# One-hots of the edge pass: from ACT in two operations to Pool in one comparison each

## The diff under test

ACT no longer makes the one-hots. It copies the receivers' numbers of the next four slots to a double-buffered tile `where`, beside the copy of the senders' indices, once every four slots, and before that waits for the one-hots made so far. Pool, after the two gathers of a slot, makes that slot's two one-hots, one `tensor_scalar` with `is_equal` each. Pool runs one slot more at the end, with a one-hot and no gather, since PE transposes one slot ahead.

```diff
-        off = sb("t_off", [P, 2, 2, T])
+        where = sb("t_where", [P, 2, 2 * MAC])
...
         @block.gpsimd
...
-                for h in range(2):
+                for h in range(2 if live(i, u) else 0):
                     col = 2 * (u % MAC) + h
                     nc.gpsimd.indirect_dma_start(
                         kv[:, u % U, h, :], None, kv_d,
                         bass.IndirectOffsetOnAxis(ap=index[:, u // MAC % 2, col:col + 1], axis=0)
                     ).then_inc(landed[u % U], 16)
+                for h in range(2):
+                    col = 2 * (u % MAC) + h
+                    t = nc.gpsimd.tensor_scalar(oh[:, u % U, h, :], iota_t[:], where[:, u // MAC % 2, col:col + 1], None,
+                                                ALU.is_equal)
+                t.then_inc(oh_ready, 1)
...
-            steps(pool, 0, gather)
+            steps(pool, 1, gather)
...
         @block.scalar
...
             def stage(i, u):
-                nc.scalar.copy(index[:, u // MAC % 2, :], slot_src[:, bass.ds((i + u) * 2, 2 * MAC)]
-                               ).then_inc(index_ready, 1)
+                cols = bass.ds((i + u) * 2, 2 * MAC)
+                nc.scalar.copy(where[:, u // MAC % 2, :], slot_dst[:, cols])
+                nc.scalar.copy(index[:, u // MAC % 2, :], slot_src[:, cols]).then_inc(index_ready, 1)
...
-            def hots(i, u):
-                act.wait_ge(off_ready, i + u + 1)
-                if not isinstance(i, int) or i + u >= U:
-                    act.wait_ge(summed, i + u - U + 1)
-                nc.scalar.activation(oh[:, u % U], off[:, u % 2], ACT.Relu, scale=-1.0, bias=1.0).then_inc(oh_ready, 1)
...
                     if not isinstance(i, int) or i + u:
                         act.wait_ge(prod, i + u)
+                        act.wait_ge(oh_ready, i + u)
                     stage(i, u + MAC)
-                if live(i, u + 2):
-                    distances(nc, off, iota_t, slot_dst, i + u + 2, u % 2).then_inc(off_ready, 1)
                 if live(i, u + 1):
                     turn_onehots(i, u + 1)
-                if live(i, u + 2):
-                    hots(i, u + 2)
                 if live(i, u - 5):
                     weigh(i, u - 5)
                     note_shift(i, u - 5)
 
             stage(0, 0)
-            for b in range(2):
-                distances(nc, off, iota_t, slot_dst, b, b).then_inc(off_ready, 1)
-                hots(0, b)
             turn_onehots(0, 0)
```

More of the change, by code:

```diff
@@ L934, in attention @@
         psT = ph.enter_context(nc.psum_tensor("t_psT", [P, 512], F32))
-        (index_ready, turn, off_ready, oh_ready, ohT_psum, ohT_ready, q_ready, prod, reduced, masked, top_ready, topT,
+        (index_ready, turn, oh_ready, ohT_psum, ohT_ready, q_ready, prod, reduced, masked, top_ready, topT,
          here_ready, run_ready, spread, shift_ready, w_ready, msg_ready, summed, added, cleared, noted, half_ready, final_ready) = (
-            sem("t_" + n) for n in ("index_ready", "turn", "off_ready", "oh_ready", "ohT_psum", "ohT_ready", "q_ready",
+            sem("t_" + n) for n in ("index_ready", "turn", "oh_ready", "ohT_psum", "ohT_ready", "q_ready",
                                     "prod", "reduced", "masked", "top_ready", "topT", "here_ready", "run_ready",
```

## What the kernel has to compute

```python
K, Q, V = ((x @ W + b).reshape(-1, 8, 64) for W, b in ((Wk, bk), (Wq, bq), (Wv, bv)))   # x: 3125 x 512
att = einsum('mhd,mhd->mh', Q[receivers], K[senders]) / sqrt(64)
att = exp(att + 3.0 - att.max())
ssum = segment_sum(att, receivers, num_segments=3125)
att = where(ssum[receivers] == 0, 0.0, att / ssum[receivers])
agg = segment_sum(att[..., None] * V[senders], receivers, num_segments=3125)
```

## Baseline

| | before |
|---|---|
| time, median of 3 runs | 4558.7 us (4549.05 to 4573.35) |
| profiled execution | 4568.06 us, span 4566.3 us |
| busy, whole span | PE 82%, DVE 56%, ACT 30%, Pool 12% |
| edge pass, 1,500 to 1,800 us: busy of 300 us | PE 279.0, DVE 239.7, ACT 207.6, Pool 120.2 |
| granted TensorE clock there | 0.97 of full speed |

### Profiler output for the unedited kernel

One profiled execution on the slowest core, in us unless ns is written; L12 is line 12 of the kernel. 1 busy time (PEld: TensorE's weight loads), 2 busy tenths in 40 slices (PEclk: granted clock), 3 DMA queues, 4 the chain that ended last, 5 costly groups with the idle time before them and its releaser, 6 DMA issues. The chain is left out here.

```text
span 4566.3 us, 62899 instructions
## 1 busy us (share of the span) xinstructions
PE 3765.1 (82%) x16697; PEld 2589.7 (57%) x16698; DVE 2543.5 (56%) x5771; ACT 1386.2 (30%) x4318; POOL 547.4 (12%) x541
## 2 busy tenths in 40 slices
PE   0188886677999999999767928998998999599999
PEld 0155554333444444444442216897897789498988
DVE  9787776887888778788693042343333221422221
ACT  0000001554767666677512311111111000312211
POOL 0000000002444344444231000000000000000000
PEclk9999998998999999999888959999999999799999
DMA  3110000235666666666410045567557554310100
GB/s 126 42 68 25 26 28 19 112 154 196 216 212 212 208 211 212 208 216 214 128 42 9 0 157 173 162 199 252 166 163 259 169 149 124 113 41 22 38 26 22
DMA packets 252779, 584.31 MB, mean 128 GB/s; under 512 B 24840, under 2 KB 120200, under 8 KB 251109
## 3 DMA queue, kind: packets, MB, share of 16 engines
q1 hardware_dynamic: 185829, 339.25, 22.9%
q0 software_dynamic: 66816, 243.30, 16.7%
HBM read 468.90 MB, written 113.56 MB: 128 GB/s over the span
## 5 line engine op out<-in xcount | busy, mean ns | idle before, releaser
L1862 PE MATMUL psA<-adj,x_hi 125*128 125x500 f32 (+1 forms) x2100 | 775.5, 369 | 132.5 <-DMA adj<-adj_d 131.6
L1862 PE MATMUL psA<-adj,x_lo 125*128 125x500 f32 (+1 forms) x2100 | 772.6, 368 | 0.0
L954 POOL DMA_INDIRECT t_kv<-kv_d,t_index x464 | 465.5, 1003 | 1003.7 <-PE t_psE L1082 585.6
L1862 PEld LDWEIGHTS psA<-adj,x_hi 125*128 125x128 f32 x2100 | 399.1, 190 | 183.6 <-DMA adj<-adj_d 134.5
L1075 PE MATMUL t_psA<-t_kv,t_oh 128*125 128x512 f32 x928 | 483.1, 623 | 12.8 <-issue 1.6
L1051 PE MATMUL t_psQ<-q,t_ohT 125*128 x928 | 462.2, 622 | 30.8 <-issue 29.9
L997 ACT ACTIVATE t_kv<-t_kv,t_e 128x64 f32<-128x64 f32 x1856 | 465.4, 336 | 0.0
L1862 PEld LDWEIGHTS psA<-adj,x_lo 125*128 125x128 f32 x2100 | 399.2, 190 | 46.2
L1956 DVE TENSOR_TENSOR z_lo<-psA,z_hi 128x500 fp32r<-128x500 f32 (+1 forms) x84 | 46.5, 615 | 601.8 <-ACT z_hi L1910 601.8
L1110 DVE TENSOR_TENSOR t_kv<-t_psQ,t_kv 128x1024 f32<-128x1024 f32 x232 | 283.8, 1223 | 127.5 <-PE t_psQ L1051 125.8
L1075 PEld LDWEIGHTS t_psA<-t_kv,t_oh 128*125 128x125 f32 x928 | 165.8, 193 | 264.4 <-ACT t_kv L997 142.0
(11 more groups left out here) (408 smaller groups left out, 6801.8 us busy)
## 6 DMA issues: line engine op xcount, KB each, us to landing
adj<-adj_d SPq DMA_DIRECT2D x300, 250.0 KB, 2.7
adj<-adj_d SPq DMA_DIRECT2D x225, 188.0 KB, 2.5
adj_d<-slab SPq DMA_DIRECT2D x4, 6250.0 KB
adj_d<-slab SPq DMA_DIRECT2D x3, 4700.0 KB
member<-key_d SPq DMA_DIRECT2D x8, 1664.0 KB, 19.7
hi_d<-st_hi SPq DMA_DIRECT2D x50, 256.0 KB, 2.0
lo_d<-st_lo SPq DMA_DIRECT2D x50, 256.0 KB, 2.3
x_hi<-hi_d SPq DMA_DIRECT2D x10, 1280.0 KB, 12.0
```

The costliest lines, as they stand in the source:

```text
L954: nc.gpsimd.indirect_dma_start(kv[:, u % U, h, :], None, kv_d, bass.IndirectOffsetOnAxis(ap=index[:, u // MAC % 2, col:col + 1], axis=0)). ...
L1862: t = nc.tensor.matmul(psA[:, f, 0:w], xs[k][0:T, s, f * P:(f + 1) * P], ring[0:T, n % AR, 0:w], start=(s == 0 and k == 0), stop=(s == NT ...
```

## A guess before measuring

PE was taken to bound the edge pass (busy 279 of 300 us). A gain of 0.27 us x 2 slots x 58 groups = 31 us, minus about 2 us for Pool's later slots, gave 4,530 us, range 4,505 to 4,600.

## Timing with the edit

The edit cost 1.3% of the run time.

The changed kernel takes 4619.19 us (median of 4 runs, 4615.54 to 4623.91) against 4558.36 us: ratio 1.0131, 95% interval 1.0102 to 1.016. It is 61 us slower where 28 us faster was forecast.

What follows compares the result with a forecast made beforehand.

Steps and rivals of the forecast that it cites:

- ACT's relief: Edge pass: without the Relu ahead, ACT's eight products move up about 0.3 us, cutting PE's message-matmul stall; 31 us in all.
- ready near 1521.0, before the transposes at 1521.44: Edge-pass slot: after gathers ending at 1520.10, Pool's two comparisons (0.82 us) finish the one-hots before PE's transposes start.
- The rival named in the prediction: Edge pass: Pool comparison of 1 us or more, or DVE-delayed; about 4,620 us; chance 0.20 of over 0.5% slower.

## Afterwards

### Why the prediction was wrong

**The main cause.** The change makes the kernel 61 us slower (4619.2 against 4558.4 us) because the one-hots now come at the end of a serial chain on Pool, too late for PE, the busiest engine of the edge pass, and because a late one-hot lays bare a register load of PE that was hidden. From the sums that free the buffer to the transposes that need the one-hots it is 4.6 us: 0.8 us until Pool starts, 2.5 us for two gathers, 1.2 us for two comparisons. PE's own work between the two is 4.0 us. The loss needs both halves. With the same comparisons ahead of the gathers, and nothing else changed, the kernel takes 4553.6 us, 66 us less. With the comparisons left behind the gathers, but PE's register load moved to the head of the slot, it takes 4533.1 us, 86 us less, although PE still waits for Pool; the kernel before with that move takes 4539.9, so that the change then costs nothing. The mere work of Pool is not the cause: added to the kernel before, with nobody waiting for it, it costs 6 us.

**The delay is paid twice.** Once in four slots PE idles about 0.4 us for the one-hots, and then 0.46 us more ahead of the query matmul. The profile names ACT's copy of the transposed one-hots for the second gap; it is PE's own load of the number of the slot's tile into a register, which is hidden as long as PE has queued work and stands open behind a wait. In the changed kernel these gaps make up 55.8 us in the loop, before 29.7. The four slots of a group, measured from transposes to transposes at a granted clock of 1.00, show where the time went (us, one group of each trace; the second slot is the one that ends in the wait for Pool, the fourth is the one in which PE turns the maxima of the scores and waits for DVE's sums):

| | first, behind the shift | second | third | fourth | sum |
|---|---|---|---|---|---|
| kernel before | 4.86 | 4.46 | 4.46 | 5.62 | 19.40 |
| changed kernel | 4.91 | 4.73 | 4.83 | 6.04 | 20.51 |
| one comparison a slot instead of two | 4.86 | 4.16 | 4.79 | 5.98 | 19.79 |
| comparisons ahead of the gathers | 4.89 | 4.15 | 4.15 | 5.97 | 19.16 |
| nobody makes one-hots | 4.86 | 4.16 | 4.16 | 5.92 | 19.10 |
| changed kernel, register load early | 4.15 | 4.61 | 4.21 | 6.06 | 19.03 |
| kernel before, register load early | 4.71 | 4.46 | 4.46 | 5.67 | 19.30 |

A slot in the middle takes 4.16 us when neither ACT nor Pool holds it up. ACT's relief is 0.30 us in each of two slots (4.46 to 4.16). Against that stand 0.57 us in the second slot, the wait for Pool; 0.67 us in the third, the register load behind that wait; and 0.42 us in the fourth. Times 58 groups, an estimate: 35 us gained, and 33, 39 and 24 us lost. The first two losses are the price of the late one-hots; the last comes with the relief itself, since the fourth slot is nearly as long with nobody making one-hots (5.92).

**The step that failed: "ready near 1521.0, before the transposes at 1521.44".** The prediction let the one-hots be ready 0.44 us before PE starts the transposes, or 0.15 us once the stall is gone, and took that as in time. Two things were wrong in it. The size: two comparisons were put at 0.82 us from a copy of the same shape, and took 1.22 us. And the deadline: it is not the transposes' start. PE's instruction stream has to be past the wait for the one-hots early enough to load the register behind it. The run with a single comparison a slot (the other one-hot is left out from the ninth slot on) shows it, since 0.62 us of comparison is less than the 0.82 us that the prediction took for two: PE's waits for Pool fall from 25.9 to 3.5 us, the gaps behind them only from 55.8 to 48.1 us, and the time is still 4603.1 us. With the one-hots ready less than 0.2 us ahead of the transposes, the query matmul starts 0.85 to 1.00 us behind them; from 0.6 us on it starts after the usual 0.3 us. With the register load early, the same short slack costs nothing (0.29 to 0.40 us). So the right size of the comparison alone would not have saved the forecast.

The Trainium skill, page "GPSIMD Engine Reference", section 3.1, gives, for a body of at most two operations, 1.03 cycles per element; at the 1.2 GHz that the section counts with, an estimate for 125 elements, dispatch not counted, is 0.11 us. The trace has 0.62 us for the whole comparison, and the measurement decides.

**The gain of ACT's relief was mis-sized too.** The forecast was 31 us: the Relu no longer delays the eight products, so the stall in two message matmuls of every four goes. The mechanism held: these matmuls take 1.94 us instead of 2.24, 33.5 us over all of them. But with nobody making one-hots (that part of the computation is left out) the kernel gains 7 us (4555.2 against 4561.9), because the sum had no term for DVE: PE, that much sooner at the turned maxima, waits there for DVE's sums, 31.5 us in the loop instead of 11.4. The other part of the difference is the start, where even this kernel makes its first pairs behind gathers and DVE's first product comes about 5 us later than before.

**The rival named in the prediction** was a comparison of 1 us or more, or one held up by DVE, with every second slot stalled and 4,620 us. That the time came out like this is luck: a comparison took 0.62 us, one slot in four waited, and the rest came from the register load and DVE. Contention between Pool and DVE is not the cause either: DVE's product of two SBUF tiles took 684 ns before and 685 ns after. Only with the comparisons ahead of the gathers did it grow, to 737 ns, 12 us of busy time, and the comparisons from 622 to 653 ns. The Trainium skill, page "SBUF — State Buffer", section "SBUF: two separate sides", says that a DVE operation with two SBUF inputs and a GpSimd operation that reads SBUF exclude each other from the shared port pair; by that rule, this lengthening agrees in its direction, and no run here separates the two further.

**What stays open.** By the groups of the table the loop grew by 1.11 us x 58 = 64 us, and the start by 5 us; the traces' spans differ by 51 us and the medians by 61. The profiled execution of the kernel before was one of its slower ones (4568 us, granted clock 0.98 in the loop against 1.00), and the clock is a part of this that no run held still. The same goes for the run with a single comparison a slot: by its groups it should have gained an estimated 42 us and gained 16, at a granted clock of 0.97 against 1.00. No run has both the comparisons ahead of the gathers and the register load early.

### What to carry to other kernels

Before moving work to an idle engine, take the path from the event that frees its buffer to the instruction that needs its result, and compare it with the time the busiest engine takes between the same two events; the idle share of the receiving engine (88% of the span here, and 60% of the edge pass) says nothing about it. The deadline is where the consumer's instruction stream meets the wait, with whatever stands behind that wait and is hidden now (here a register load), not where its next instruction starts. Within the receiving engine, put the result that is wanted first ahead of work with slack: the gathers here had it, the one-hots didn't. And look behind the wait for what it lays bare: moving one register load was worth more here (86 us) than the order on Pool (66 us).

### What the runs showed of the hardware

- A register load of PE behind a wait that has emptied its queue leaves 0.44 to 0.56 us of idle time in the slots looked at, and with the lost overlap costs a slot about 0.7 us (4.83 or 4.91 us instead of 4.21 or 4.15); ahead of the wait no gap is left. The profile puts the gap down to "issue" (kernel before) or to ACT's copy of the transposed one-hots (changed kernel), which the query matmul behind it does not need.
- A comparison of 128x125 fp32 against a value per partition takes 0.62 us on Pool (593 ns at least), half as much again as a copy of that shape (0.41 us).
- Two indirect gathers on Pool take 2.2 to 2.5 us in the slots shown (a single one 0.94 to 1.41 us), and the first starts 0.8 us after the matmul that it waits for has ended.
